# Routing of a vision-transformer block in another order: dispatch in the scores' banks, one joint norm for two chunks

## The edit

The three tables get another order, and stages are split: ACT's R becomes N (norm of the row), E (exponentials), Y (second copy) and Z (gate, which was the second half of DVE's G); DVE's R gives up its last operation as B, and K becomes P and S, with a maximum that writes the integer row number at once. The rank's own-expert marker is built into the constants (8192 off), so that O needs no `own`. The D products accumulate in banks 2 and 3, which the last scores used, and no longer in 4 and 5. Five fewer filling products run, and the wait for the last scores ahead of group 6's context is gone. GpSimd computes the norms of chunks 3 and 4 in one set of operations after both chunks' moments. ACT runs a last set of stages, `extra(NG, "b")`, between its copy of `x_T` and the increment of `hid_ready`. SP loads the rows of tile 1 before those of tile 0.

```diff
-RANK_BANK = [7, 7, 2, 6, 7]
-COUNT_BANK = 3
+COUNT_BANK = 6
+DISPATCH = 2
+IDLE_BANK = 4
 PE_EXTRA = {
     (2, "a"): [("W", 0)],
     (3, "a"): [("X", 0)],
@@ -86,36 +88,33 @@
     (4, "b"): [("W", 1)],
     (5, "a"): [("X", 1)],
     (5, "b"): [("R", 1)],
-    (6, "first"): [("F", 3), ("W", 2)],
-    (6, "a"): [("K", 1)],
-    (6, "mid"): [("X", 2)],
-    (6, "b"): [("F", 3), ("R", 2)],
-    (7, "a"): [("W", 3), ("K", 2)],
-    (7, "b"): [("F", 1), ("X", 3), ("W", 4), ("R", 3), ("X", 4), ("D", 0), ("R", 4), ("D", 1), ("K", 3), ("D", 2),
-               ("K", 4), ("C", 4), ("D", 3), ("D", 4)],
+    (6, "a"): [("W", 2)],
+    (6, "mid"): [("K", 1), ("D", 0)],
+    (6, "b"): [("X", 2)],
+    (7, "a"): [("W", 3), ("R", 2)],
+    (7, "b"): [("D", 1), ("X", 3), ("W", 4), ("K", 2), ("R", 3), ("X", 4), ("F", 1), ("D", 2), ("R", 4), ("K", 3),
+               ("F", 1), ("D", 3), ("K", 4), ("C", 4), ("D", 4)],
 }
 ACT_EXTRA = {
     (3, "a"): [("X", 0)],
-    (3, "b"): [("R", 0)],
+    (3, "b"): [("N", 0), ("E", 0), ("Y", 0)],
+    (4, "b"): [("Z", 0)],
     (5, "a"): [("X", 1)],
-    (5, "b"): [("R", 1)],
-    (6, "b"): [("X", 2)],
-    (7, "a"): [("R", 2)],
-    (7, "b"): [("X", 3), ("X", 4), ("R", 3), ("R", 4)],
+    (6, "b"): [("X", 2), ("N", 1), ("E", 1), ("Y", 1)],
+    (7, "b"): [("Z", 1), ("X", 3), ("N", 2), ("X", 4), ("E", 2), ("Y", 2), ("N", 3), ("N", 4), ("E", 3), ("Y", 3)],
+    (8, "b"): [("Z", 2), ("E", 4), ("Y", 4), ("Z", 3), ("Z", 4)],
 }
 DVE_EXTRA = {
     (2, "a"): [("W", 0), ("M", 0)],
-    (3, "b"): [("R", 0)],
-    (4, "a"): [("O", 0), ("K", 0), ("G", 0)],
+    (3, "b"): [("R", 0), ("B", 0)],
+    (4, "a"): [("O", 0), ("P", 0), ("S", 0), ("G", 0)],
     (4, "b"): [("W", 1), ("M", 1)],
-    (5, "b"): [("R", 1)],
-    (6, "first"): [("W", 2)],
-    (6, "a"): [("M", 2), ("O", 1), ("K", 1), ("G", 1)],
-    (6, "b"): [("R", 2)],
-    (7, "a"): [("W", 3), ("M", 3), ("O", 2)],
-    (7, "b"): [("W", 4), ("M", 4), ("K", 2), ("R", 3), ("G", 2), ("R", 4), ("O", 3), ("O", 4)],
-    (8, "a"): [("K", 3), ("G", 3)],
-    (8, "b"): [("K", 4), ("G", 4)],
+    (5, "b"): [("R", 1), ("B", 1)],
+    (6, "a"): [("W", 2), ("M", 2), ("O", 1), ("P", 1), ("S", 1)],
+    (7, "a"): [("W", 3), ("M", 3), ("G", 1), ("R", 2), ("B", 2)],
+    (7, "b"): [("W", 4), ("M", 4), ("R", 3), ("O", 2), ("R", 4), ("O", 3), ("O", 4)],
+    (8, "a"): [("P", 2), ("S", 2), ("G", 2), ("P", 3), ("B", 3), ("B", 4)],
+    (8, "b"): [("S", 3), ("G", 3), ("P", 4), ("S", 4), ("G", 4)],
...
-    c[:, C_UPPER:C_UPPER + P] = p[:, None] < p[None]
+    c[:, C_UPPER:C_UPPER + P] = (p[:, None] < p[None]) - FAR * np.eye(P)
...
-    c[:, C_BASE:C_BASE + E] = np.arange(E)[None] * (EROWS / P)
+    c[:, C_BASE:C_BASE + E] = (np.arange(E)[None] * EROWS + FAR) / P
...
-            for i in range(2):
+            for i in (1, 0):
                 load_x(i * EROWS, i)
...
+            def shift_of(c, many=1):
+                n = rows_of(c) if many == 1 else P
+                col = slice(c, c + many)
+                pool.wait_ge(stats2_ready, c + many)
+                pool.tensor_scalar(var[0:n, col, 0], mv[0:n, col, 1], EPS, None, ALU.add)
+                chain(pool.tensor_scalar(var[0:n, col, 1], mv[0:n, col, 1], EPS, -0.5, ALU.add, ALU.mult))
+                chain(pool.tensor_tensor(root[0:n, col], var[0:n, col, 0], half[0:n, 0:1].to_broadcast([n, many]),
+                                         ALU.pow))
+                if many == 1:
+                    chain(pool.tensor_scalar(newton[0:n, col], root[0:n, col], var[0:n, c, 1:2], root[0:n, col],
+                                             ALU.mult, ALU.mult))
+                    chain(pool.tensor_scalar(rstd[0:n, col], newton[0:n, col], 1.5, root[0:n, col],
+                                             ALU.add, ALU.mult))
+                    pool.tensor_scalar(shift_n[0:n, col], mv[0:n, c, 0:1], rstd[0:n, col], -1.0,
+                                       ALU.mult, ALU.mult).then_inc(norm_ready, 1)
+                    return
+                pool.tensor_scalar(shift_n[0:n, col], mv[0:n, col, 0], -1.0, None, ALU.mult)
+                chain(pool.tensor_tensor(newton[0:n, col], root[0:n, col], var[0:n, col, 1], ALU.mult))
+                chain(pool.tensor_tensor(newton[0:n, col], newton[0:n, col], root[0:n, col], ALU.mult))
+                chain(pool.tensor_scalar(newton[0:n, col], newton[0:n, col], 1.5, None, ALU.add))
+                chain(pool.tensor_tensor(rstd[0:n, col], newton[0:n, col], root[0:n, col], ALU.mult))
+                pool.tensor_tensor(shift_n[0:n, col], shift_n[0:n, col], rstd[0:n, col],
+                                   ALU.mult).then_inc(norm_ready, many)
+            def scatter(c):
...
-            shift_of(3)
-            shift_of(4)
-            scatter(2)
-            scatter(3)
-            scatter(4)
+            shift_of(3, 2)
+            for c in range(2, NC):
+                scatter(c)
...
-                    if stage == "R":
+                    if stage in ("N", "Y"):
+                        j = (stage == "Y") * 1
                         act.wait_ge(norm_ready, c + 1)
-                        act.activation(xr[0:n, c, 0, 0:D], h[0:n, c, :], ACT.Identity, bias=shift_n[0:n, c:c + 1],
-                                       scale=rstd[0:n, c:c + 1]).then_inc(xn2_ready, 1)
+                        act.activation(xr[0:n, c, j, 0:D], h[0:n, c, :], ACT.Identity, bias=shift_n[0:n, c:c + 1],
+                                       scale=rstd[0:n, c:c + 1]).then_inc((xn2_ready, copy2_ready)[j], 1)
+                    if stage == "Z":
+                        act.wait_ge(den_ready, c + 1)
+                        act.activation(xr[0:n, c, :, D + 1], ex[0:n, c, 0:TOPK], ACT.Copy,
+                                       scale=den[0:n, c:c + 1]).then_inc(gate_ready, 1)
+                    if stage == "E":
+                        act.wait_ge(norm_ready, c + 1)
                         act.wait_ge(neg_ready, c + 1)
                         act.activation(ex[0:n, c, :], below[0:n, c, :], ACT.Exp, scale=rstd[0:n, c:c + 1],
                                        accum_out=den[0:n, c:c + 1]).then_inc(ex_ready, 1)
-                        act.activation(xr[0:n, c, 1, 0:D], h[0:n, c, :], ACT.Identity, bias=shift_n[0:n, c:c + 1],
-                                       scale=rstd[0:n, c:c + 1]).then_inc(xn2_ready, 1)
...
             act.wait_ge(xT_done, 1)
-            act.activation(x_T[:, 0, :], ps[:, DOWN, 0:CAP], ACT.Copy).then_inc(xT_ready, 1)
+            act.activation(x_T[:, 0, :], ps[:, DISPATCH, 0:CAP], ACT.Copy).then_inc(xT_ready, 1)
+            extra(NG, "b")
             act.nop().then_inc(hid_ready, FC // 2)
...
-                    if stage == "K":
+                    if stage == "P":
                         dve.wait_ge(rank_done, c + 1)
                         dve.tensor_tensor(
                             place_k[0:n, c, :, :], mask[0:n, c, :, :],
-                            ps[0:n, RANK_BANK[c], 16:16 + E].unsqueeze(1).to_broadcast([n, TOPK, E]),
+                            ps[0:n, bank, 16:16 + E].unsqueeze(1).to_broadcast([n, TOPK, E]),
                             ALU.mult).then_inc(place_ready, 1)
+                    if stage == "S":
                         dve.wait_ge(place_ready, c + 1)
-                        chain(dve.tensor_reduce(slot_f[0:n, c, :], place_k[0:n, c, :, :], AX.X, ALU.add))
-                        dve.tensor_copy(slot[0:n, c, :], slot_f[0:n, c, :]).then_inc(slots_ready, 1)
+                        dve.tensor_reduce(slot[0:n, c, :], place_k[0:n, c, :, :], AX.X, ALU.max).then_inc(slots_ready, 1)
                     if stage == "G":
                         dve.wait_ge(ex_ready, c + 1)
-                        chain(dve.reciprocal(den[0:n, c:c + 1], den[0:n, c:c + 1]))
-                        dve.tensor_scalar(xr[0:n, c, :, D + 1], ex[0:n, c, 0:TOPK], den[0:n, c:c + 1], None,
-                                          ALU.mult).then_inc(gate_ready, 1)
+                        dve.reciprocal(den[0:n, c:c + 1], den[0:n, c:c + 1]).then_inc(den_ready, 1)
                     if stage == "O":
                         dve.wait_ge(rank_done, c + 1)
-                        dve.wait_ge(step, own_at[c])
                         dve.tensor_scalar(pick[0:n, c, :], cst[0:n, C_ORDER:C_ORDER + CAP],
-                                          ps[0:n, RANK_BANK[c], 16:17], own[0:n, col],
-                                          ALU.is_equal, ALU.mult).then_inc(pick_ready, 1)
+                                          ps[0:n, CHUNK_BANK[c], 16:17], None,
+                                          ALU.is_equal).then_inc(pick_ready, 1)
...
                         if c == 0:
-                            pe.wait_ge(pT_ready, 2 * NG)
-                        pe.wait_ge(xn2_ready, 2 * c + 1)
+                            pe.wait_ge(shifted, NG)
+                        pe.wait_ge(xn2_ready, c + 1)
                         pe.wait_ge(pick_ready, c + 1)
```

(38 more changed lines are left out.)

## The computation

```python
h = tokens(x)                                  # patches @ W.T + b, class token, positions: 16 images x 37 tokens x 256
h = h + attention(layernorm(h))                # 16 heads, 4 key/value heads, causal
xg = layernorm(h).reshape(8 groups, tokens, 256)
probs = softmax(xg @ w_router); idx = top_k(probs, 2)          # 8 experts, two per token
expert_in = einsum('gth,gtec->gech', xg, dispatch)             # rows gathered by expert
e_out = gelu(expert_in @ wi[e]) @ wo[e]                        # 256 -> 1024 -> 256
h = h + einsum('gech,gtec->gth', e_out, combine)               # weighted by probs
```

## The kernel as it stood

| what | us |
|---|---|
| time, median of 3 runs | 169.29 (168.56 to 169.51) |
| the profiled execution's own time | 169.26 |
| its span, from the first to the last instruction | 167.3 |
| PE busy | 148.9 (89%) |
| DVE, ACT, POOL busy | 76.1, 60.6, 47.3 |

### One profiled run, no edit

How to read it: one execution, slowest core, us unless ns; L and a number is a source line. 1 busy time by engine, 2 the same in 40 slices (tenths; PEclk the granted TensorE clock), 3 DMA queues, 4 the chain that set the end, 5 groups by cost and what they waited for, 6 DMA issues and landing times.

```text
span 167.3 us, 3215 instructions
## 1 busy us (share of the span) xinstructions
PE 148.9 (89%) x1119; PEld 134.3 (80%) x1120; DVE 76.1 (45%) x244; ACT 60.6 (36%) x125; POOL 47.3 (28%) x70
## 2 busy tenths in 40 slices
PE   5999898989999899969799789999999999999800
PEld 1787587878899777759788789998999999999700
DVE  2767679767789967974002301252121321231120
ACT  0203381745456664472502603425160343422000
POOL 3002210000040827767000610426006150426051
PEclk9999999999999999987999999999999999999995
DMA  5999999000010211113385897687998979542213
GB/s 172 357 368 399 397 379 351 20 0 4 4 33 0 98 35 65 53 37 118 77 282 153 235 320 233 231 189 246 334 281 266 263 235 275 175 53 27 27 14 45
DMA packets 19411, 28.66 MB, mean 171 GB/s; under 512 B 2271, under 2 KB 14116, under 8 KB 19396
## 3 DMA queue, kind: packets, MB, share of 16 engines
q1 hardware_dynamic: 15860, 24.50, 43.4%
q0 software_dynamic: 2528, 3.12, 10.7%
q10 hardware_dynamic: 1008, 0.82, 1.5%
HBM read 22.54 MB, written 5.91 MB: 170 GB/s over the span
## 4 chain that ended last, share of the span: by engine, by line
PE 41%; DMA 4%; issue 2%; POOLq 1%; POOL 1%; DVE 1%; ACT 0%; SPq 0%
PE ps L1242 19%; PE ps L1222 18%; DMA x_sb<-rows 3%; PE ps L1255 2%; DMA rows<-xr,slot 2%; PE ps L1186 2%; POOLq L189 1%; POOL rows L507 1%; POOL out L532 0%; DVE yT L924 0%; ACT hidT L653 0%; DVE y_sb L928 0%; SPq L406 0%; POOLq L370 0%; POOLq L542 0%
## 5 line engine op out<-in xcount | busy, mean ns | idle before, releaser
L532 POOL DMA_INDIRECT out<-y_sb,to x16 | 23.5, 1469 | 60.5 <-DVE y_sb L928 58.1
L1222 PE MATMUL ps<-x_T,wi_sb 128*128 128x192 f32 (+2 forms) x256 | 39.2, 311 | 1.3 <-DVE x_T L886 0.8
L1242 PE MATMUL ps<-hidT,w_sb 128*128 128x192 f32 (+2 forms) x256 | 37.7, 302 | 2.7 <-issue 1.5
L1222 PEld LDWEIGHTS ps<-x_T,wi_sb 128*128 128x128 f32 x256 | 37.1, 196 | 2.4 <-issue 1.2
L1242 PEld LDWEIGHTS ps<-hidT,w_sb 128*128 128x128 f32 x256 | 35.5, 190 | 3.4 <-ACT hidT L653 1.7
L653 ACT ACTIVATE hidT<-ps 128x448 f32<-128x448 f32 x32 | 17.3, 544 | 51.6 <-PE ps L1222 49.5
L928 DVE TENSOR_SCALAR y_sb<-ps,row_gate 112x256 f32<-112x256 f32 x16 | 7.0, 479 | 22.3 <-PE ps L1255 22.3
L960 PE MATMUL ps<-w_tok_sb,patches_sb 128*128 128x256 f32 (+1 forms) x60 | 14.9, 399 | 0.0
L910 DVE COPY x_T<-ps 128x448 f32<-128x448 f32 x7 | 4.4, 625 | 22.8 <-PE ps L1186 22.8
L924 DVE COPY yT<-ps 128x448 f32<-128x448 f32 x8 | 5.0, 624 | 19.7 <-PE ps L1242 19.7
L960 PEld LDWEIGHTS ps<-w_tok_sb,patches_sb 128*128 128x128 f32 (+1 forms) x60 | 11.0, 193 | 3.3 <-DMA w_tok_sb<-in_w_tok 1.3
(11 more groups left out here) (126 smaller groups left out, 188.8 us busy)
## 6 DMA issues: line engine op xcount, KB each, us to landing
wi_sb<-in_wi SPq DMA_DIRECT2D x8, 1024.0 KB, 6.7
w_sb<-in_w SPq DMA_DIRECT2D x8, 1024.0 KB
rows<-spare SPq DMA_DIRECT2D x1, 1904.0 KB, 10.0
x_sb<-rows SPq DMA_DIRECT2D x8, 238.0 KB, 4.5
patches_sb<-in_patches SPq DMA_DIRECT2D x6, 296.0 KB, 5.1
w_tok_sb<-in_w_tok ACTq DMA_DIRECT2D x6, 128.0 KB, 5.9
out<-h SPq DMA_DIRECT2D x4, 128.0 KB
cst<-in_consts SPq DMA_DIRECT2D x1, 296.5 KB, 7.2
```

The source lines that it names most:

```text
L532: pool.indirect_dma_start(out=out, out_offset=bass.IndirectOffsetOnAxis(ap=to[:, i, r:r + 1], axis=0), in_=y_sb[:, i, r, :], in_offset=Non ...
L1222: mm = pe.matmul(dst[:, :, 0:n], wi_sb[:, i, m, f * P:(f + 1) * P], x_T[:, m, :].rearrange("p (r n) -> p r n", r=2)[:, :, 0:n], start=(m = ...
L1242: mm = pe.matmul(dst[:, :, 0:n], w2_sb[:, i, f, m * P:(m + 1) * P], hidT[:, f, :].rearrange("p (r n) -> p r n", r=2)[:, :, 0:n], start=(f ...
```

## Forecast, written ahead of the run

The prediction took the hand-over from routing to experts, through the load of tile 1's rows, as the bound; 169.3 + 2.1 (late scatters) - 0.4 (swapped loads) + 0.5 (dispatch end) = 171.5 us, range 168.8 to 173.6.

## On the chip

The edit cost 1.8% of the run time.

The changed kernel takes 171.67 us (median of 10 runs, 171.26 to 172.66), the kernel before 168.71 us beside it (10 runs, 167.48 to 169.90). The ratio is 1.0179, with a 95% interval of 1.0140 to 1.0219: slower, by close to 2%. The profiled execution took 171.85 us, one more 173.69. All ratios here leave out executions over 1.5% above the fastest of the same kernel, so they can differ from the quotient of two medians.

A forecast was written before the change was run, and what follows sets the result against it.

The forecast's parts named there:

- the scatters become late because the gate of chunk 2 now follows the copy of x_T: Last six scatters on GpSimd: held by ACT's later gate, they begin near 74.6 us, 2.1 us later than 72.48.
- The end of the dispatch products: Hand-over from routing to experts: dispatch products on PE end unmoved to half a microsecond later; 0.5 in the sum.
- From the end of the copy to the first scatter: After ACT's copy of x_T: a few tenths for gate and hand-over before the scatters begin.
- this norm wait for chunk 4's moments: Joint norm of chunks 3 and 4: shorter than two single ones, but starts only after chunk 4's moments, behind more PE work.
- the first expert product starts about 2 us later: PE after dispatch: ACT's exponential, row copy and three gates, about 2 us, move the product from 74.47 to near 76.4.
- the longer pause makes a full clock no likelier: First expert product, 7.06 us, partly at clock 0.50: PE's longer pause makes a full clock no likelier; no size given.
- both sides, loaded rows and PE, are delayed together: Hand-over to experts: the scatter-and-load side and the PE side each give about 2 us of delay.
- a shift of the transposes of tile 1's rows moves the end one for one: Transposes at 86.99 us: PE behind them is the chain almost without a gap, so any shift reaches the end in full.
- The sum: Whole kernel: 169.3 + 2.1 - 0.4 + 0.5 = 171.5 us.
- The swap of the two loads: Row loads of tiles 0 and 1: swapping gives back about half of their 0.80 us of issue, 0.4 us.
- The other side of the forecast: Dispatch ends over 2 us earlier through dropped fillers, freed wait and joint norm: 168.3 us; chance of faster 0.20.

## Afterwards

### Why the prediction was right

The forecast of 171.5 us met a measured 171.67 us, and its mechanism held in direction: the change puts ACT's and DVE's last routing stages behind the end of the dispatch products (the D products), and with them both the scatters and the start of the experts become late. The main cause of the slowdown is that late placement: when these stages alone were moved ahead of ACT's copy of the first tile's input, with the joint norm, the swapped loads and the banks left as changed, the kernel took 170.48 us beside 169.39 of the kernel before, and the ratio fell from 1.0179 (1.0140 to 1.0219) to 1.0053 (1.0018 to 1.0088), with the last six scatters beginning at 71.97 us as against 78.02. The sizes in the forecast did not hold, and that they add up to the measured time is luck.

- That the scatters become late because the gate of chunk 2 now follows the copy of x_T: right in kind, mis-sized. Forecast was a start near 74.6, measured 78.02; before it was 72.48. The end of the dispatch products, taken as moved by at most half a microsecond, moved by 2.72 (73.66 to 76.38). This is the term that was too small. From the end of the copy to the first scatter it took 1.08 us, where the forecast had about 0.5.
- Where these 2.72 us came from: the fourth product started 0.67 us later, since it had to wait for the joint norm. The forecast had this norm wait for chunk 4's moments; in fact they were ready at 66.65, earlier than before (67.91), and the norm began at 67.94, behind a scatter that had itself waited 2.43 us for a gate moved to a later stage of DVE and ACT. The joint norm is shorter than two single ones, as forecast (3.20 us against 4.80), but chunk 3 alone would have been ready after 2.36. The other 2.05 us arose behind that start: PE had idled 2.45 us, its clock fell to 1.2 GHz (0.50 granted), each of the two last products took over 1.8 us and not 1.0, and the small products of ranks and counts, which the kernel before had run ahead of both, now stood between them.
- That the first expert product starts about 2 us later: 77.72 and not 74.47, 3.25 later. The prediction blamed the stages that ACT now runs between its copy and the release of the experts, and put them at about 2 us; in fact 2.72 of the 3.25 are the later dispatch and 0.53 the stages. With the release alone put ahead of them the kernel took 171.54 us, no measurable gain.
- That the longer pause makes a full clock no likelier: right, and more than that; the low clock lasted from near 70 to 84 us, and the product took 8.49 us and not 7.06. But it is not what sets the time alone: with ten filling products in PE's gap the clock stayed up until the first product, and the kernel took 171.80 us.
- That both sides, loaded rows and PE, are delayed together: right. In the changed kernel the rows landed about 0.6 us before PE came to use them, so that a faster PE alone soon meets the load: with fillers in both of PE's gaps the first product took 5.47 us and PE then waited 2.73 us for the rows.
- That a shift of the transposes of tile 1's rows moves the end one for one: not so. In the changed kernel they were 3.62 us later and the span 2.6 longer; with the last stages moved ahead, 2.6 later and 1.2 longer; with PE's first gap filled, 2.2 later and 2.5 longer.
- The sum came out by errors that cancel: the delay at this point was 3.62 us and not 2.2, and about 1.0 us was given back behind it, where the kernel before had waits of its own.
- The swap of the two loads, 0.4 us in the sum, was not run by itself; with the loads issued at 86.73, PE shows no wait for its rows at 90.61.
- The other side of the forecast, a faster kernel, wanted a dispatch that ends over 2 us earlier; it ended 2.72 us later.

What stays open: the remaining half per cent; how much of the recovered part belongs to the scatters and how much to the earlier release; and the share of the joint norm. With two single norms again the kernel took 171.90 us in four runs, with an interval (1.0049 to 1.0279) too wide to tell. The release alone brought 0.15 per cent, inside its interval; there PE stopped for 1.07 us just behind the first product, so this run does not price it cleanly.

### What to carry to other kernels

A stage that is moved to a quieter place in an engine's order also moves everything that waits for it on other engines: with a gate of 0.29 us and its neighbours behind a copy, six scatters began 6 us later than with them ahead of it. Where two chains meet, as PE's products and the loaded rows here, mending one of them may show nothing; look in the trace for the wait that appears in its place. Before filling an engine's gaps to keep its clock, see what comes last behind them: here the full clock turned into a wait for a load. And a time that was forecast to 0.2 us can rest on terms that were each off by more: check the terms, not only the sum.

### What the runs showed of the hardware

Filling PE's pauses raised the granted clock and gained nothing. With both pauses around the last dispatch products filled, the clock was 1.00 through the first tile and the kernel took 173.75 us, where it took 171.80 with the first pause alone filled: PE stood still for the rows, and the clock fell at another place, 0.72 from 102 to 106 us, where the changed kernel has 1.00. The levels are those that the Trainium skill gives in "TensorE: Matmul & The Clock Gate", Part 1, 1.2 and 2.4 GHz; the trace agrees, a dispatch product took 1.86 us at a clock of 0.50 and 1.02 us at 1.00.

In all these kernels PE stops at the second product of tile 1, for 0.5 to 3.0 us, with no releaser in the profile. In every trace the queue that carries instructions moves one packet 1.5 to 3.7 us ahead of the end of that stop; in the kernel that has the last stages ahead of the copy and ten fillers, for the stop from 94.97 to 97.94, in the microsecond 95 to 96 (packets, MB, share of 16 engines):

```profile
...
q8 instruction: 1, 0.02, 7.0%
...
```

The Trainium skill says in "Runtime: NRT & Kernel Launch", Instruction fetch mechanics, that a taken branch to a page of instructions that is not held makes the engine wait for a fetch. The product lies in a branch by the tile's width, and the traces agree in place and order; but other packets of this queue came without a stop of PE (in the changed kernel one from 93 to 94 us), and no run took the fetch away, so it is not shown that it is the cause.

The end of a scatter on GpSimd is not the end of its transfer: the last one ended at 85.32 (84.41 + 0.91), and the loads that wait for all ten were issued 1.41 us later. The Trainium skill has this in "Perfetto Trace Analysis", DMA Instruction — SWDGE (GPSIMD): the profiler's end is that of the descriptors, not of the data. The trace agrees.
